# Memory attention of a six-stage decoder: one sequence at a time in f32, or half-sequences staggered in three passes of 16-bit parts

## The chip, the cores and the metric

The kernel runs on one core of a Trainium2 chip. The metric is the device time of one execution in microseconds (us). The times shown are of unprofiled runs; every row below comes from one profiled execution, whose span is a little different. Engines: PE (TensorE), DVE (VectorE), ACT (ScalarE), POOL (GpSimd), SP (SyncE, which issues the DMAs).

## What is computed

A decoder of two layers over x of 8 sequences x 256 rows x 256. Six stages run one after the other, each ending in x = layernorm(x + stage(x)). The change touches the fifth, attention of the rows over 1601 context vectors ("memory tokens") of each sequence:

```python
def _L1_xattn_ref(hidden_states, memory_tokens, memory_mask):
    scale = 1.0 / jnp.sqrt(jnp.asarray(D, hidden_states.dtype))
    scores = jnp.einsum('bsd,bmd->bsm', hidden_states, memory_tokens) * scale
    scores = jnp.where(memory_mask[:, None, :], scores, neg_inf)
    attn = jax.nn.softmax(scores, axis=-1)
    readout = jnp.einsum('bsm,bmd->bsd', attn, memory_tokens)
    return jnp.where(valid_b[:, None, None], readout, jnp.zeros_like(readout))
```

## The kernel before

Each stage opens with fresh SBUF buffers and semaphores and ends with a barrier of all engines, so no work of two stages overlaps. Five engine programs run side by side inside a stage and wait on semaphores; the order on each engine is the order in which the code issues its instructions, by hand. Nothing is scheduled by a tool.

`memory_stage` loops over the 8 sequences. A sequence has ST = 2 half-sequences of P = 128 rows. The 1601 context vectors fall into NC = 4 chunks (512, 512, 512, 65), one PSUM bank each (banks 0 to 3), and into 13 tiles of 128, which go in SLOTS = 4 groups (4, 4, 4, 1) through two PSUM banks (4 and 5). Per sequence:

- SP loads the keys (`ctxT`, 1.6 MB), the values (`ctx`, 1.5 MB), the mask `m8` and the rows `xb`, each into one buffer, as soon as that buffer has been read.
- POOL turns the mask into an addend `am` (128x1601), copies xb to `xr`, and makes the layernorm's rstd (`norm_pool`).
- PE transposes x, makes the scores of both halves, then turns (transposes) the probabilities and mixes them with the values, half by half, all in f32.
- DVE adds the mask and takes the maxima from each score bank, makes the sums' reciprocal, adds the residual (`z`) and normalises (`norm_dve`, the last step of which writes `xo` with two TENSOR_SCALARs, L192).
- ACT copies the transposed x, takes the exponentials (one ACTIVATE over 1601) and copies the turned probabilities out of PSUM.

The PE program of one sequence is `scores(0) scores(1) turn_probs(0) mix(0) turn_probs(1) mix(1)`. The first, `cross` stage of attention already works with 16-bit parts: an f32 tensor is split into hi = f16(x) and lo = f16(x - hi), and a product is taken as hi.hi + hi.lo + lo.hi. Its rows serve below as prices.

Of the kernel before, what the change touches and what calls it, by code (L numbers as in the profile page):

```python
# [18 lines left out]
F16 = mybir.dt.float16  # L19
# [6 lines left out]
P = 128  # L26
B = 8
# [1302 lines left out]
def memory_stage(k, x_in, x_out, ctxT_in, ctx_in, mask_in):  # L1330
# [8 lines left out]
    SCALE = float(D) ** -0.5  # L1339
    G = BANK // P  # L1340
    SLOTS = (ET + G - 1) // G
    NT = ST * SLOTS
    s = Stage(k, "memory", x_in, x_out)
    ctxT, ctx = s.sb("ctxT", [P, DC, E]), s.sb("ctx", [P, ET, D])
    m8 = s.sb("m8", [P, E], U8)
    am = s.sb("am", [P, E])
    any_ = s.sb("any", [P, 1])
    sc = [s.sb(f"sc{n}", [P, E]) for n in range(ST)]
    pT = [s.sb(f"pT{n}", [P, ET, P]) for n in range(ST)]
    mx, nmx, sums, rs = s.sb("mx", [P, ST, NC]), s.sb("nmx", [P, ST]), s.sb("sums", [P, ST]), s.sb("rs", [P, ST])  # L1350
    (ctxT_loaded, ctx_loaded, m_loaded, am_ready, any_ready, sc_ps, sc_read, nmx_ready, exp_done, t_ps, t_ev, o_ps, dve_own) = (
        s.sem(n) for n in ("ctxT_loaded", "ctx_loaded", "m_loaded", "am_ready", "any_ready", "sc_ps", "sc_read", "nmx_ready",
                           "exp_done", "t_ps", "t_ev", "o_ps", "dve_own"))
    TB, OB, XB = (4, 5), 6, 7

    with nc.Block() as block:
        @block.sync
        def _(sp):
            def context(i):
                later = not isinstance(i, int)  # L1360
                if later:
                    sp.wait_ge(am_ready, at(i, 1, 0))
                    sp.wait_ge(any_ready, at(i, 1, 0))
                    s.carry(sp)
                sp.dma_start(m8[:], one(mask_in, i).partition_broadcast(P)).then_inc(m_loaded, 16)
                if later:
                    sp.wait_ge(sc_ps, at(i, NC * ST, 0))
                    s.carry(sp)
                sp.dma_start(ctxT[:], one(ctxT_in, i).rearrange("(c p) e -> p c e", p=P)).then_inc(ctxT_loaded, 16)
                if later:  # L1370
                    sp.wait_ge(o_ps, at(i, ST, 0))
                    s.carry(sp)
                c = one(ctx_in, i)
                sp.dma_start(ctx[:, 0:FULL, :], c[0:FULL * P, :].rearrange("(e p) d -> p e d", p=P))\
                  .then_inc(ctx_loaded, 16)
                sp.dma_start(ctx[0:rows[-1], FULL, :], c[FULL * P:E, :]).then_inc(ctx_loaded, 16)

            s.rows_dma(sp, context)

        @block.gpsimd  # L1380
        def _(pool):
            def slots(i):
                pool.wait_ge(m_loaded, at(i, 16, 16))
                s.carry(pool)
                pool.tensor_scalar(am[:], m8[:], 1.0, 1e30 / SCALE, ALU.subtract, ALU.mult).then_inc(am_ready, 1)

            slots(0)
            with pool.Fori(0, B - 1) as i:
                s.keep_x(pool, i)
                pool.wait_ge(sc_read, at(i, NC * ST, NC * ST))  # L1390
                slots(i + 1)
                s.norm_pool(pool, i)
            s.keep_x(pool, B - 1)
            s.norm_pool(pool, B - 1)

        @block.tensor
        def _(pe):
            with pe.Fori(0, B) as i:
                def scores(st):
                    for c, (e0, w) in enumerate(chunks):  # L1400
                        if st >= 1:
                            pe.wait_ge(sc_read, at(i, NC * ST, NC * (st - 1) + c + 1))
                        for dc in range(DC):
                            last = pe.matmul(ps[:, c, 0:w], s.xT[:, dc, st * P:(st + 1) * P], ctxT[:, dc, e0:e0 + w],
                                             start=dc == 0, stop=dc == DC - 1)
                        last.then_inc(sc_ps, 1)

                def turn_probs(st):
                    pe.wait_ge(exp_done, at(i, ST, st + 1))
                    for j in range(SLOTS):  # L1410
                        n = SLOTS * st + j
                        if n >= 2:
                            pe.wait_ge(t_ev, at(i, NT, n - 1))
                        for e in range(G * j, min(G * j + G, ET)):
                            last = pe.transpose(ps[0:rows[e], TB[n % 2], (e % G) * P:(e % G + 1) * P],
                                                sc[st][:, e * P:e * P + rows[e]], ident[:])
                        last.then_inc(t_ps, 1)

                def mix(st):
                    pe.wait_ge(t_ev, at(i, NT, SLOTS * (st + 1)))  # L1420
                    if st == 0:
                        pe.wait_ge(s.z_made, at(i, 1, 1))
                    for e in range(ET):
                        last = pe.matmul(ps[:, OB, st * D:(st + 1) * D], pT[st][0:rows[e], e, :], ctx[0:rows[e], e, :],
                                         start=e == 0, stop=e == ET - 1)
                    last.then_inc(o_ps, 1)

                s.transpose_x(pe, i, ps[:, XB, :])
                pe.wait_ge(s.xT_ready, at(i, 1, 1))
                pe.wait_ge(ctxT_loaded, at(i, 16, 16))  # L1430
                scores(0)
                scores(1)
                turn_probs(0)
                pe.wait_ge(ctx_loaded, at(i, 32, 32))
                mix(0)
                turn_probs(1)
                mix(1)

        @block.scalar
        def _(act):  # L1440
            with act.Fori(0, B) as i:
                s.copy_xT(act, i, ps[:, XB, :])
                for st in range(ST):
                    act.wait_ge(nmx_ready, at(i, ST, st + 1))
                    act.activation(sc[st][:], sc[st][:], ACT.Exp, bias=nmx[:, st:st + 1], scale=SCALE,
                                   accum_out=sums[:, st:st + 1]).then_inc(exp_done, 1)
                    for j in range(SLOTS):
                        n = SLOTS * st + j
                        act.wait_ge(t_ps, at(i, NT, n + 1))
                        ne = min(G, ET - G * j)  # L1450
                        m = P if ne == G else rows[-1]
                        act.copy(pT[st][0:m, G * j:G * j + ne, :].rearrange("p e s -> p (e s)"),
                                 ps[0:m, TB[n % 2], 0:ne * P]).then_inc(t_ev, 1)

        @block.vector
        def _(dve):
            s.credits(dve)

            def sequence(i, before):
                own = Chain(dve, dve_own, ST + 2, i)  # L1460
                dve.wait_ge(am_ready, at(i, 1, 1))
                for st in range(ST):
                    for c, (e0, w) in enumerate(chunks):
                        dve.wait_ge(sc_ps, at(i, NC * ST, NC * st + c + 1))
                        s.carry(dve)
                        dve.tensor_tensor_reduce(sc[st][:, e0:e0 + w], ps[:, c, 0:w], am[:, e0:e0 + w], 1.0, -3.0e38,
                                                 ALU.add, ALU.max, mx[:, st, c:c + 1]).then_inc(sc_read, 1)
                    dve.wait_ge(sc_read, at(i, NC * ST, NC * st + NC))
                    own(dve.tensor_reduce(nmx[:, st:st + 1], mx[:, st, :], AX_X, ALU.max, negate=True))
                    dve.tensor_scalar(nmx[:, st:st + 1], nmx[:, st:st + 1], SCALE, None, ALU.mult)\  # L1470
                       .then_inc(nmx_ready, 1)
                    if st == 0:
                        s.norm_before(dve, before)
                dve.wait_ge(m_loaded, at(i, 16, 16))
                dve.tensor_reduce(any_[:], m8[:], AX_X, ALU.max).then_inc(any_ready, 1)
                dve.wait_ge(any_ready, at(i, 1, 1))
                dve.wait_ge(exp_done, at(i, ST, ST))
# [12 lines left out]


# [801 lines left out]
```

## Time and profile before

| | us |
|---|---|
| unprofiled runs, median (lowest to highest of 3) | 3813.56 (3813.07 to 3816.24) |
| profiled execution, its own time | 3815.89 |
| its span | 3813.8 |
| memory stage, first DMA issue to last store issue | 3372.11 to 3628.42, so 256.3 |
| mean granted TensorE clock over the run | 0.921 |

The page gives the busy time of each engine over the whole span; the stage has limits of its own, so it is read from a window of its stretch. A granted clock of 1.00 means 2.4 GHz, 0.50 means 1.2 GHz. "Idle before" in a row is the time in which the engine stood still ahead of it, with what released it.

### The profile page before, as it was taken

Reading aid. Unit: us, or ns where it says so; the run is one execution under the profiler, and the core shown is the slowest. Engines: PE = TensorE matmul, PEld = TensorE weight load, DVE = VectorE, ACT = ScalarE, POOL = GpSimd, SP = SyncE. Lnnn points to the kernel's source line nnn. Section 1 sums busy time; section 2 is a strip of 40 time slices with the busy share of each in tenths; the row PEclk is TensorE's granted clock in tenths of the full one; section 3 lists DMA queues with packets and bytes.
Section 4 is the critical chain, followed back from the end, with each engine's and each line's share of the span. In section 5 each row is a group of like instructions: output and inputs, shape, how many; then the busy total and the mean of one; then the engine's idle time right before and its main releaser. Section 6 shows DMA issues by size and latency. Waiting matters only on the chain. (4 is left out here: it accounts for less than half of the span.)

```text
span 3813.8 us, 75081 instructions
## 1 busy us (share of the span) xinstructions
PE 3183.9 (83%) x22244; PEld 2206.7 (58%) x22244; DVE 2512.7 (66%) x7034; ACT 1886.1 (49%) x4247; POOL 1591.0 (42%) x1495
## 2 busy tenths in 40 slices
PE   7689999899898998989989878477777777779975
PEld 6547557466575674755756645354455555446665
DVE  4487687776877778768777623387788788743302
ACT  5455455454554554545545422265556666532233
POOL 0066566565765666656666500033332223312200
PEclk9799999999999999999999989787789888789988
DMA  1326346165362561634616510200000000024321
GB/s 39 123 47 99 71 85 98 49 103 91 64 99 63 89 110 45 100 77 75 99 38 98 87 39 17 90 2 7 7 8 8 8 2 7 5 88 139 111 76 39
DMA packets 605672, 238.35 MB, mean 62 GB/s; under 512 B 546842, under 2 KB 596514, under 8 KB 603554
## 3 DMA queue, kind: packets, MB, share of 16 engines
q1 hardware_dynamic: 605218, 232.96, 29.7%
q8 instruction: 204, 3.34, 0.4%
q14 instruction: 250, 2.05, 0.2%
HBM read 83.91 MB, written 12.58 MB: 25 GB/s over the span
## 5 line engine op out<-in xcount | busy, mean ns | idle before, releaser
L1042 DVE CUSTOM_DVE_ANT_0 cross_sc_sb<-ps,cross_mask_sb 128x512 f32<-128x512 f32 (+1 forms) x1024 | 575.9, 572 | 156.2 <-PE ps L810 134.6
L966 ACT ACTIVATE cross_sc_sb<-cross_sc_sb,cross_nmx_sb 128x1024 f32<-128x1024 f32 (+1 forms) x512 | 494.0, 965 | 319.3 <-DVE cross_nmx_sb L1049 319.3
L856 PE MATMUL ps<-cross_pT_sb,cross_v_hi_sb 128*128 128x256 f16 (+1 forms) x3328 | 598.2, 273 | 20.7 <-DVE cross_pT_sb L1110 16.6
L856 PE MATMUL ps<-cross_pT_sb,cross_v_lo_sb 128*128 128x256 f16 (+1 forms) x1664 | 453.2, 272 | 0.0
L856 PEld LDWEIGHTS ps<-cross_pT_sb,cross_v_hi_sb 128*128 128x128 f16 (+1 forms) x3328 | 313.1, 100 | 122.6 <-DVE cross_pT_sb L1110 25.2
L810 PE MATMUL ps<-cross_kT_hi_sb,cross_qT_hi_sb 128*128 128x512 f16 (+1 forms) x1024 | 345.0, 338 | 9.8 <-DVE cross_mx_sb L1042 9.2
L1110 DVE TENSOR_TENSOR cross_pT_sb<-ps,cross_pT_sb 128x512 f16<-128x512 f32 (+1 forms) x512 | 249.4, 487 | 149.5 <-ACT cross_pT_sb L992 149.4
L810 PE MATMUL ps<-cross_kT_lo_sb,cross_qT_hi_sb 128*128 128x512 f16 (+1 forms) x1024 | 345.9, 338 | 0.0
L810 PE MATMUL ps<-cross_kT_hi_sb,cross_qT_lo_sb 128*128 128x512 f16 (+1 forms) x1024 | 343.7, 337 | 0.0
L746 POOL CAST cross_bq_sb<-cross_sc_sb 128x1024 f16<-128x1024 f32 x256 | 265.3, 1036 | 150.1 <-ACT cross_sc_sb L966 150.1
L992 ACT CAST cross_pT_sb<-ps 128x512 f16<-128x512 f32 (+1 forms) x512 | 212.8, 416 | 174.9 <-PE ps L829 174.6
L736 POOL TENSOR_TENSOR cross_raw_sb<-cross_oT_sb,cross_raw_sb 128x256 f16<-128x256 f32 x128 | 85.7, 670 | 367.5 <-ACT cross_raw_sb L980 367.5
L829 PE MATMUL ps<-ident,cross_sc_sb 128*128 128x128 f32 (+1 forms) x1280 | 229.6, 277 | 11.0 <-DVE cross_pT_sb L1110 6.5
L1816 ACT ACTIVATE rotary_sc_sb<-rotary_sc_sb,rotary_nmx_sb 128x128 f32<-128x128 f32 (+1 forms) x512 | 230.0, 455 | 17.2 <-POOL rotary_nmx_sb L1632 17.2
L946 ACT ACTIVATE cross_sc_sb<-cross_raw_sb 128x512 f32<-128x512 f32 (+1 forms) x168 | 106.0, 631 | 265.8 <-DVE cross_raw_sb L1065 265.8
L829 PEld LDWEIGHTS ps<-ident,cross_sc_sb 128*128 128x128 f32 (+1 forms) x1280 | 159.1, 140 | 111.9 <-DVE cross_pT_sb L1110 67.3
L1669 PE MATMUL ps<-rotary_ident_sb,rotary_split_sb 128*128 128x128 f16 x768 | 79.8, 268 | 145.2 <-POOL rotary_split_sb L1615 87.4
L724 POOL TENSOR_TENSOR cross_rr_sb<-cross_msq_sb,neg_half 128x4 f32<-128x4 f32 x168 | 169.2, 1007 | 75.2 <-DVE cross_msq_sb L1095 52.5
L748 POOL TENSOR_TENSOR cross_xT_sb<-cross_sc_sb,cross_bq_sb 128x1024 f16<-128x1024 f32 x88 | 187.6, 2131 | 7.0
L748 POOL TENSOR_TENSOR cross_bq_sb<-cross_sc_sb,cross_bq_sb 128x1024 f16<-128x1024 f32 x88 | 187.5, 2130 | 7.0
L1632 POOL TENSOR_SCALAR rotary_nmx_sb<-rotary_mx_sb 128x2 f32<-128x2 f32 x256 | 49.1, 192 | 336.2 <-DVE rotary_mx_sb L1933 336.2
L1933 DVE CUSTOM_DVE_ANT_0 rotary_sc_sb<-ps,rotary_cm_sb 128x128 f32<-128x128 f32 (+1 forms) x512 | 160.8, 351 | 41.7 <-PE ps L1678 41.2
(366 smaller groups left out, 8354.9 us busy)
## 6 DMA issues: line engine op xcount, KB each, us to landing
cross_ctxT_sb<-ctxT SPq DMA_DIRECT2D x8, 1601.0 KB, 7.6
memory_ctxT_sb<-ctxT SPq DMA_DIRECT2D x8, 1601.0 KB, 7.6
memory_ctx_sb<-ctx SPq DMA_DIRECT2D x8, 1536.0 KB
cross_bq_sb<-x_bq SPq DMA_DIRECT2D x8, 1024.0 KB, 4.9
cross_pT_sb<-cross_bq_sb SPq DMA_TRANSPOSE x344, 3.1
rows<-gla_xo_sb SPq DMA_DIRECT2D x8, 256.0 KB, 2.1
cross_xb_sb<-rows SPq DMA_DIRECT2D x8, 256.0 KB, 2.8
rows<-cross_xo_sb SPq DMA_DIRECT2D x8, 256.0 KB, 2.3
```

Source lines behind the costliest of these rows:

```text
L724: pool.tensor_tensor(rr[:, j % 3, :], msq[:, j % 2, :], k.neg_half[:, 0:NKV], ALU.pow)\
L746: pool.tensor_copy(hi, p).then_inc(split_hi, 1)
L748: pool.tensor_tensor(lo, p, hi, ALU.subtract).then_inc(split_lo, 1)
L810: last = pe.matmul(bank(SB[x % 3])[:, 0:w], qT[q][:, u, (n % G) * P:(n % G + 1) * P], kT[kk][:, g, e0:e0 + w], start=q + kk == 0, stop=q == 1)
L829: last = pe.transpose(t_bank(x)[0:rows[e], (e % G) * P:(e % G + 1) * P], sc[n % 3][:, e * P:e * P + rows[e]], ident[:])
L856: last = pe.matmul(bank(OB[m % 2])[:, 0:2 * P], v[vv][0:rows[e], e, g * HD:(g + 1) * HD], pT(m % 2, pp, e)[0:rows[e]].rearrange("p g s -> ...
L966: ins = act.activation(piece, piece, ACT.Exp, bias=nmx[:, n % 3:n % 3 + 1], accum_out=sums[:, n, part:part + 1])
L992: act.copy(pT_p[m % 2][0][0:r, G * j - DT:G * j - DT + ne, n % 2, :], t_bank(t_index[n, j])[0:r, 0:ne * P].rearrange("p (e s) -> p e s", e ...
L1042: dve.tensor_tensor_reduce(sc[n % 3][:, e0:e0 + w], bank(SB[x % 3])[:, 0:w], mask[:, st, e0:e0 + w], 1.0, -3.0e38, ALU.add, ALU.max, mx[:, ...
L1110: dve.tensor_tensor(lo, t_bank(t_index[n, j])[0:r, 0:ne * P].rearrange("p (e s) -> p e s", e=ne), hi, ALU.subtract).then_inc(t_dve, 1)
L1816: last = act.activation(part, part, ACT.Exp, bias=nmx[:, n % 4, st:st + 1], scale=SCALE, accum_out=sums[:, n, st:st + 1])
L1933: dve.tensor_tensor_reduce(sc[n % 4][:, a:b], ps[:, n % 3, a:b], cm[:, a:b], 1.0, -3.0e38, ALU.add, ALU.max, mx[:, n % 4, st:st + 1]).then ...
```

## The change

`memory_stage` alone is rewritten; the five other stages and their instructions are as before.

- **Three passes.** Every f32 product becomes three f16 matmuls (`PASSES`). The keys, the values, the transposed x and the turned probabilities are split into hi (ACT) and lo (POOL for keys and values, DVE for x and probabilities).
- **One sequence ahead.** The parts of keys and values have two buffers each, `c_p` and `v_p`. In the loop over half-sequences n (sequence i = n // 2), the keys of sequence i+1 are split in the even half n = 2i and its values in the odd half n = 2i+1. The f32 buffers in which they land, `c_in` and `v_in`, are single.
- **Staggered halves.** Within a half, PE goes through j = 0 to 3 with `scores(n+1, j)`, `mix(n-1, j)`, `turn(n, j)`. ACT and DVE are interleaved alike. The loops over sequences are written out (no Fori).
- The exponential is cut in two (1024 and 577 columns). The test for an all-masked sequence is made from the maximum (`any_`), not by a reduction of the mask. `reciprocal(n)` is made per half, with two TENSOR_TENSORs of two SBUF inputs. x has three buffers and is no longer copied.

The core of the diff, added lines only (the removed ones are the function printed above):

```diff
+            for i in range(B):
+                if i + 1 < B:
+                    sp.wait_ge(c_ready, NC * (i + 1))
+                    keys(i + 1)
+                    sp.wait_ge(v_ready, SLOTS * (i + 1))
+                    values(i + 1)
+                if i + 2 < B:
+                    sp.wait_ge(am_ready, i + 1)
+                    mask(i + 2)
+                    if i >= 1:
+                        sp.wait_ge(s.z_made, ST * i)
+                    load(i + 2)
+                if i >= 1:
+                    s.store_x(sp, i - 1)
...
         @block.gpsimd
...
+            for n in range(NH):
+                i, st = divmod(n, ST)
+                if st == 0 and i + 1 < B:
+                    slots(i + 1)
+                for j in range(SLOTS):
+                    if i + 1 < B:
+                        if st == 0:
+                            keys_lo(i + 1, j)
+                        else:
+                            values_lo(i + 1, j)
+                if st == 1 and i >= 1:
+                    s.norm_pool(pool, i - 1)
...
         @block.tensor
...
+            def mix(n, j):
+                i, st = divmod(n, ST)
+                pe.wait_ge(t_lo, index[n, j] + 1)
+                pe.wait_ge(v_ready, SLOTS * i + j + 1)
+                if n >= 2 and j == 0:
+                    pe.wait_ge(s.z_made, n)
...
+            for n in range(NH):
+                i, st = divmod(n, ST)
+                for j in range(SLOTS):
+                    if n + 1 < NH:
+                        scores(n + 1, j)
+                    if n >= 1:
+                        mix(n - 1, j)
+                    turn(n, j)
+                if st == 0 and i + 1 < B:
+                    turn_x(i + 1)
...
         @block.vector
...
+            def reciprocal(n):
...
+                dve.tensor_scalar(any_[:, x], mxn[:, x], -1e30, None, ALU.is_gt)
+                dve.wait_ge(exp_done, 2 * n + 2)
+                dve.tensor_tensor(rs[:, x], sums[:, n % 2, 0:1], sums[:, n % 2, 1:2], ALU.add).then_inc(sums_made, 1)
+                dve.wait_ge(sums_made, n + 1)
+                own(dve.reciprocal(rs[:, x], rs[:, x]))
+                own(dve.tensor_tensor(rs[:, x], rs[:, x], any_[:, x], ALU.mult))
...
+            for n in range(NH):
+                i, st = divmod(n, ST)
+                if n >= 2:
+                    residual(n - 2)
+                if st == 1 and i >= 1:
+                    statistics(i - 1)
+                for j in range(SLOTS):
+                    if n + 1 < NH:
+                        maxima(n + 1, j)
+                    probs_lo(n, j)
+                    if j == 0:
+                        reciprocal(n)
+                if st == 0 and i + 1 < B:
+                    x_lo(i + 1)
+                if st == 1 and i >= 1:
+                    normalised(i - 1)
```

Three places where the order changes. First SP's queue in the loop of before (the body of one Fori turn): the mask, keys and values of the next sequence are issued ahead of the store.

```order
L117 DMA memory_xb_sb<-rows 128x2x256
L1365 REGISTER_ALU
L1365 DMA memory_m_sb<-kept 128x1601
L1367 REGISTER_ALU
L1369 ISA
L1369 DMA memory_ctxT_sb<-ctxT 128x2x1601
L1371 REGISTER_ALU
L1374 DMA memory_ctx_sb<-ctx 128x12x256
L1376 ISA
L1376 DMA memory_ctx_sb<-ctx 65x256
L121 ISA
L121 DMA rows<-memory_xo_sb 128x2x256
```

The same queue after, with buffer numbers in the names, from the store of sequence i-1 on (`c_in` takes the keys, `v_in` the values):

```order
L121 DMA rows_5<-memory_xo_sb 128x2x256
L1385 DMA memory_c_in_sb<-ctxT 128x2x1601
L1392 DMA memory_v_in_sb<-ctx 128x12x256
L1394 DMA memory_v_in_sb<-ctx 65x256
L1388 DMA memory_m80_sb<-kept 128x1601
L1382 DMA memory_xr_sb<-rows_4 128x2x256
L121 DMA rows_5<-memory_xo_sb 128x2x256
L1385 DMA memory_c_in_sb<-ctxT 128x2x1601
```

The keys of sequence i+2 now stand behind the store of sequence i-1, and that store waits for the end of half 2i+1.

Second, POOL after, in one full turn (L1425 makes `am`, L1431 the keys' lo parts, L1438 the values', L200 the rstd):

```order
L1438 TENSOR_TENSOR memory_v_lo_sb<-memory_v_in_sb,memory_v_hi_sb 65x256
L200 TENSOR_TENSOR memory_rstd_sb<-memory_ve_sb,neg_half 128x2
L1425 TENSOR_SCALAR memory_am_sb<-memory_m_sb 128x1601
L1431 TENSOR_TENSOR memory_c_lo_sb<-memory_c_in_sb,memory_c_hi_sb 128x2x512 x3
L1431 TENSOR_TENSOR memory_c_lo_sb<-memory_c_in_sb,memory_c_hi_sb 128x2x65
L1438 TENSOR_TENSOR memory_v_lo_sb<-memory_v_in_sb,memory_v_hi_sb 128x1024 x3
```

In the loop of before POOL has COPY (L142), TENSOR_SCALAR (L1385, am) and TENSOR_TENSOR (L200, rstd), in this order. Now the mask's addend stands right behind the rstd, and eight subtractions are new.

Third, ACT after, in an even half: each piece of the next keys (L1547) stands ahead of a piece of this half's probabilities (L1574); L1539 is the transposed x.

```order
L1547 CAST memory_c_hi_sb<-memory_c_in_sb 128x2x512
L1574 CAST memory_pT_hi_sb<-ps 128x512
L1547 CAST memory_c_hi_sb<-memory_c_in_sb 128x2x512
L1574 CAST memory_pT_hi_sb<-ps 128x512
L1547 CAST memory_c_hi_sb<-memory_c_in_sb 128x2x512
L1574 CAST memory_pT_hi_sb<-ps 128x512
L1547 CAST memory_c_hi_sb<-memory_c_in_sb 128x2x65
L1574 CAST memory_pT_hi_sb<-ps 65x128
L1539 CAST memory_xT_hi_sb<-ps 128x512
L1564 ACTIVATE memory_sc_sb,memory_sums_sb<-memory_sc_sb,memory_nmx_sb 128x1024
```

Before, ACT had in this place only L1445 and L1452, the exponential and the copies of the probabilities; now a piece of keys that has not landed holds up the probabilities behind it.

## Rows read from the trace of the kernel before

**Rows 1.** Window of the memory stage: us, busy time per engine, PEclk, DMA share, GB/s.

```profile
3372.10:3628.40 256.30, 217.80 (x912) 149.25 (x912) 79.75 (x256) 60.54 (x104) 55.34 (x24) 0.96 0.39 124
```

**Rows 2.** Timeline, memory stage: start us, us, engine, line, operation [idle before <-releaser].

```profile
3447.40 0.88 DVE L1484 SCALAR_TENSOR_TENSOR memory_z_sb<-ps,memory_rs_sb,memory_xr_sb 128x256 f32<-128x256 f32 x2 [12.50 <-PE ps L1424]
...
3448.37 11.41 PE L1404 MATMUL ps<-memory_ctxT_sb,memory_xT_sb 128*128 128x512 f32 x32 [0.68 <-ACT memory_xT_sb L158]
...
3624.52 0.88 DVE L1484 SCALAR_TENSOR_TENSOR memory_z_sb<-ps,memory_rs_sb,memory_xr_sb 128x256 f32<-128x256 f32 x2 [12.50 <-PE ps L1424]
...
3628.42 0.39 SPq L121 DMA_DIRECT2D rows<-memory_xo_sb  x1
```

**Rows 3.** Timeline of PE in the cross stage, at full clock, f16 matmuls back to back.

```profile
1013.21 0.60 PE L829 MATMUL ps<-ident,cross_sc_sb 128*128 128x128 f32 x4
1013.65 0.38 PE L810 MATMUL ps<-cross_kT_hi_sb,cross_qT_hi_sb 128*128 128x512 f16 x1
...
1014.08 0.38 PE L810 MATMUL ps<-cross_kT_hi_sb,cross_qT_lo_sb 128*128 128x512 f16 x1
...
1014.41 0.19 PE L810 MATMUL ps<-cross_kT_hi_sb,cross_qT_hi_sb 128*128 128x65 f16 x1
1014.44 0.20 PE L810 MATMUL ps<-cross_kT_lo_sb,cross_qT_hi_sb 128*128 128x65 f16 x1
...
1021.11 0.38 PE L856 MATMUL ps<-cross_pT_sb,cross_v_hi_sb 128*128 128x256 f16 x2
...
1021.43 0.38 PE L856 MATMUL ps<-cross_pT_sb,cross_v_hi_sb 128*128 128x256 f16 x2
```

**Rows 4.** Groups of the cross stage by form: count | busy us, mean ns | idle before.

```profile
L966 ACT ACTIVATE cross_sc_sb<-cross_sc_sb,cross_nmx_sb 128x1024 f32<-128x1024 f32 x256 | 294.4, 1150 | 319.3 <-DVE cross_nmx_sb L1049 319.3
L748 POOL TENSOR_TENSOR cross_xT_sb<-cross_sc_sb,cross_bq_sb 128x1024 f16<-128x1024 f32 x88 | 187.6, 2131 | 7.0
L1110 DVE TENSOR_TENSOR cross_pT_sb<-ps,cross_pT_sb 128x512 f16<-128x512 f32 x256 | 177.1, 692 | 141.9 <-ACT cross_pT_sb L992 141.9
L992 ACT CAST cross_pT_sb<-ps 128x512 f16<-128x512 f32 x256 | 148.9, 582 | 170.7 <-PE ps L829 170.5
L980 ACT CAST cross_raw_sb<-cross_oT_sb 128x256 f16<-128x256 f32 x128 | 51.9, 405 | 72.7 <-DVE cross_oT_sb L1126 72.7
L929 ACT CAST cross_pT_sb<-cross_ctxT_sb 128x1024 f16<-128x1024 f32 x24 | 25.1, 1047 | 20.2 <-issue 16.1 <-DVE cross_vbias_sb L1020 4.1
```

**Rows 5.** The mask's addend on POOL (ns min/median/max), and the keys' DMA (KB, us to landing).

```profile
L1385 POOL TENSOR_SCALAR memory_am_sb<-memory_m_sb x8: 5622/5628/5637, 3376.8 to 3585.5; 128x1601 f32<-128x1601 uint8 x8
memory_ctxT_sb<-ctxT SPq DMA_DIRECT2D x8, 1601.0 KB, 7.6
```

**Rows 6.** Timelines: POOL and DVE instructions that overlap; last, one form's durations.

```profile
1039.85 2.13 POOL L748 TENSOR_TENSOR cross_bq_sb<-cross_sc_sb,cross_bq_sb 128x1024 f16<-128x1024 f32 x1
1041.02 0.98 DVE L1118 TENSOR_TENSOR cross_rsum_sb<-cross_sums_sb 128x2 f32<-128x2 f32 x1
...
2589.30 1.26 POOL L144 TENSOR_TENSOR rotary_xr_sb<-rotary_xb_sb,rotary_bo_sb 128x512 f32<-128x512 f32 x1
...
L1118 DVE TENSOR_TENSOR cross_rsum_sb<-cross_sums_sb x128: 146/980/1159, 272.2 to 2173.3; 128x2 f32<-128x2 f32 x128
L192 DVE TENSOR_SCALAR rotary_xo_sb<-rotary_z_sb,rotary_mv_sb,rotary_rstd_sb x16: 401/410/1255, 2589.5 to 3368.3; 128x256 f32<-128x256 f32 x16
```

**Rows 7.** Cross stage: four transposes, then windows in the columns of rows 1.

```profile
1005.90 1.06 PE L798 MATMUL ps<-ident,cross_sc_sb 128*128 128x128 f32 x4
1002.00:1004.00 2.00, 0.44 (x4) 0.33 (x4) 1.87 (x5) 1.49 (x3) 1.74 (x3) 1.00 0.00 0
1004.00:1006.00 2.00, 1.67 (x8) 0.89 (x9) 0.80 (x3) 0.69 (x1) 1.71 (x2) 0.74 0.00 0
1006.00:1008.00 2.00, 2.00 (x8) 1.15 (x8) 1.35 (x4) 0.69 (x1) 0.00 (x0) 0.50 0.00 0
1008.00:1010.00 2.00, 1.92 (x11) 0.72 (x10) 1.92 (x7) 0.00 (x0) 0.00 (x0) 0.90 0.00 0
```

More of the change, by code:

```diff
@@ L1341, in memory_stage @@
     SLOTS = (ET + G - 1) // G
-    NT = ST * SLOTS
-    s = Stage(k, "memory", x_in, x_out)
[L1344 to L1353, printed above, removed]
@@ L1354, in memory_stage @@
-    TB, OB, XB = (4, 5), 6, 7
+    NH = B * ST
+    PASSES = ((0, 0), (0, 1), (1, 0))
+    P_LIFT = 15 * math.log(2.0)
+    CUT = 2 * BANK
+    slot_tiles = lambda j: min(G, ET - G * j)
+    slot_rows = lambda j: P if slot_tiles(j) == G else rows[-1]
+    s = Stage(k, "memory", x_in, x_out)
+    xin = [s.xb, s.xr, s.sb("xc", [P, ST, D])]
+    c_in, v_in = s.sb("c_in", [P, DC, E]), s.sb("v_in", [P, ET, D])
+    c_p = [[s.sb(f"c{n}_{part}", [P, DC, E], F16) for part in ("hi", "lo")] for n in range(2)]
@@ L1356, in memory_stage @@
+    TB, OB = (4, 5), (6, 7)
+    order = [("x", 0)]
+    for n in range(NH):
+        order += [(n, j) for j in range(SLOTS)]
+        if n % ST == 0 and n // ST + 1 < B:
+            order.append(("x", n // ST + 1))
+    index = {what: x for x, what in enumerate(order)}
+    t_bank = lambda x: ps[:, TB[x % 2], :]
+    pieces = [(G * j, min(G * j + G, ET)) for j in range(SLOTS)]
     with nc.Block() as block:
@@ new lines, in _ @@
+            load(0)
+            keys(0)
+            mask(0)
+            values(0)
+            load(1)
+            mask(1)
+            for i in range(B):
[12 more added lines that the diff above has]
+                    s.store_x(sp, i - 1)
@@ L1380, in _ @@
+            s.store_x(sp, B - 1)
+            sp.wait_ge(s.xo_stored, 16 * (B + 1))
         @block.gpsimd
@@ L1397, in _ @@
         def _(pe):
[L1398 to L1425, printed above, removed]
-                    last.then_inc(o_ps, 1)
[L1428 to L1437, printed above, removed]
@@ new lines, in scores @@
+            def scores(n, c):
+                i, st = divmod(n, ST)
+                e0, w = chunks[c]
+                if st == 0:
+                    if c == 0:
+                        pe.wait_ge(t_lo, index["x", i] + 1)
+                    pe.wait_ge(c_ready, NC * i + c + 1)
+                if n >= 1:
+                    pe.wait_ge(sc_read, NC * (n - 1) + c + 1)
+                for dc in range(DC):
+                    for lp, rp in PASSES:
+                        last = pe.matmul(ps[:, c, 0:w], xT_p[i % 2][lp][:, dc, st * P:(st + 1) * P],
+                                         c_p[i % 2][rp][:, dc, e0:e0 + w], start=dc + lp + rp == 0,
+                                         stop=dc == DC - 1 and lp == 1)
+                last.then_inc(sc_ps, 1)
@@ L1439, in _, with x_hi @@
         @block.scalar
         def _(act):
[L1441 to L1453, printed above, removed]
+            def x_hi(i):
+                x = index["x", i]
+                act.wait_ge(t_ps, x + 1)
+                if i >= 2:
+                    act.wait_ge(sc_ps, NC * ST * (i - 1))
+                act.copy(xT_p[i % 2][0][:].rearrange("p c s -> p (c s)"), t_bank(x)).then_inc(t_hi, 1)
@@ new lines, in normalised @@
+            def normalised(i):
+                dve.wait_ge(s.rstd_ready, i + 1)
+                dve.wait_ge(s.xo_stored, 16 * (i + 1))
+                for st in range(ST):
+                    last = dve.tensor_scalar(s.xo[:, st, :], s.z[:, st, :], s.mv[:, st, 0:1], s.rstd[:, st:st + 1],
+                                             ALU.subtract, ALU.mult)
+                last.then_inc(s.xo_ready, 1)
+            dve.sem_inc(s.xo_stored, 16)
+            x_lo(0)
+            for c in range(NC):
+                maxima(0, c)
@@ L1489, in memory_stage @@
+            residual(NH - 2)
+            residual(NH - 1)
+            statistics(B - 1)
+            normalised(B - 1)
     s.close()
```

236 lines of the change are left out of this document (181 added, 55 removed).

## The prediction, made before the result was known

> **What bounds the stage now.** I read the window of the stage first [rows 1]: 256.3 us, in which PE is busy 217.8 and the next engine, DVE, 79.8; the clock is 0.96. Then the timeline [rows 2]: from the z of one sequence to that of the sixth after it 3624.52 - 3447.40 = 177.12, so 29.52 us a sequence. Its scores alone are 11.41, and PE stood still for a handover of 0.68 ahead of them, while DVE had waited 12.5 us for PE at each z. So f32 matmuls set the pace and everything else hides behind them; 8 x 29.5 = 236, and 20 us are the stage's start and end (the last 3.9 of them from the last z to the last store).
>
> **What PE gains.** Start to start in the cross stage at full clock [rows 3]: two f16 matmuls of 512 columns 0.43, three of 256 columns 0.32, one of 65 columns 0.03, four f32 transposes 0.44. A half then costs 18 x 0.215 + 6 x 0.03 = 4.1 for scores, 39 x 0.108 = 4.2 for mixing, 1.4 for turning: 9.7, so 19.9 us a sequence with x, against 217.8 / 8 = 27.2 busy now [rows 1]. Were PE still the bound, with some 3 us of handovers a sequence, the stage would shrink by over 40 us.
>
> **What the others get.** By the rows of the nearest operations [rows 4, 5], small ones estimated from them: POOL a sequence am 5.63, six subtractions of 1024 columns at 2.13, two small ones near 0.4 and 0.7, rstd 0.7: 20.2, as much as PE. ACT: two exponentials at 2.1 (1.15 + 0.78 and its accumulator reads), six splits at 1.05, two small at 0.3 and 0.4, probabilities 2 x (3 x 0.58 + 0.25), x 0.58: 15.7. DVE about 16. None alone exceeds 21; the order decides.
>
> **The loop that I expect to bind.** SP issues the keys of the next sequence only after the store of an earlier one, which waits for that one's `normalised`, the last thing DVE does in an odd half. ACT wants these keys right after the exponentials of the even half that follows, ahead of its own probabilities. The keys take 7.6 us to land [rows 5], so every sequence from the fourth on pays for a DMA that "one sequence ahead" was to hide. I follow one turn from the issue of the keys (0):
>
> - 7.6 landed; ACT splits piece 0 (1.0), copies the probabilities (0.58), DVE takes their low part (0.65 pitch) and handovers of 0.05: 10.0. PE has 7.4 of work in this time (the rest of three groups of scores and mixing) and then waits for the bank that this DVE step frees.
> - DVE's `reciprocal`: two tiny TENSOR_TENSORs of two SBUF inputs. Such a one (L1118) takes 0.15 when POOL rests and typically 0.98 when it works; the one shown ends at 1042.00, POOL's at 1041.98 [rows 6]. POOL now starts its run of 2.13 us subtractions at 8.8, so the first waits until 10.95 and the second until 13.1: free at 13.15, not 10.75. (The probabilities' copy is L992's row, the low part L1110's, the split L929's, the subtraction L748's [rows 4].)
> - Two more maxima and two low parts at 0.65: 15.8. Then PE turns x (1.06 at the low clock [rows 7]), ACT 0.62, DVE 0.7: 18.3. Only now can PE start the scores that open the odd half, since they need this x.
> - Odd half on PE up to the end of the third turn: 3 x (1.29 + 1.30) + 2 x 0.44 + 0.60 = 9.25. Ahead of it PE did nearly nothing for 8 us. After such a stretch the clock fell to 0.50 and came back about 3.7 us into dense work [rows 7]; at half speed that loses 1.85. So 29.4.
> - ACT copies those probabilities (0.63) and splits the last piece of values (0.40), POOL subtracts (0.70) and makes rstd (0.75): 31.9.
> - POOL's next instruction is am, 5.63 us, and nothing holds it back. DVE's two TENSOR_SCALARs of `normalised` run against it. In rotary this pair met POOL's L144: 0.40 us became 1.26 [rows 6]. So they wait until 37.5, end at 38.0 (0.48 beyond POOL's end in the row), and the store's issue and the keys' behind it take 0.67 (two issues near the 0.39 of the store's row [rows 2], partly overlapped): 38.7.
>
> So 38.7 us a turn against 29.5. By the Trainium skill ("SBUF — State Buffer", Who interferes with whom) a VectorE instruction with two SBUF inputs, or in a two-port mode as tensor_scalar can be, and a GpSimd one share a port pair, and the second to issue blocks fully; this trace agrees, with 0.98 for 0.15. By that rule the two waits stand as I priced them; without it the turn would be 30.7.
>
> **The sum.** From the stage's first issue: keys and rows landed at 9 to 10 (estimated from the 7.6 us of the keys alone), the mask now behind them; am to 15.6; POOL's keys of sequence 0 to 22.5 and values to 29.7; am again to 35.4, keys of sequence 1 to 42.3. PE starts the second half at 42.8 (low clock), the values of sequence 1 end at 55.7, am at 61.3, the fourth half starts at 68.6, the values end at 80.5, rstd 81.2, am 86.9; the keys of sequence 3 are issued at 88. Four turns: 243. A fifth without am behind rstd (no mask is left): 33.1, 276. The last two halves and the last layernorm: half 14 and its maxima 9.0, exponential 1.3, mixing and turning 5.2, last parts 0.8, `normalised` and residual 1.4, mixing 4.2 and handover, then 3.9 as now: 25.9. Sum 301.9 against 256.3: +45.6. Against its own time of 3815.9 the profiled execution would become 3861.5; the median of before is 2.3 lower, so 3859.
>
> **Bounds.** The wait behind am lies between 0 and 5.6 a turn (the rotary pair waited for all that POOL had left); I take the whole, for the same pair in the same order behind the same rstd. The two of `reciprocal`: between 0 and 2.4; I take 2.4, as L1118's median is a wait. The clock: 0 to 1.85, and up to 5 if it stays low also in the front part; I take 1.85. Landing: 7.4 to 8.3 with what else moves, 0.7 a turn. The start, priced by one chain, may be 8 us off either way. Written-out code must be fetched; the cross stage's long bodies show no such wait for PE, so nothing, with a few us for the upper end.
>
> **Rivals.**
> - *DVE's pair gets in ahead of am* (it must start within what separates the end of rstd from am's first read; L144 started before the pair in rotary). Five waits of 5.6 fall away: 3859 - 28 = 3831. Chance 0.17. The same Trainium skill section makes the order of issue decide; by it this needs DVE first, and the sum would be this 3831.
> - *No port wait at all and a full clock*: turn 10.0, then 10.75, 13.4, x at 15.4, 24.7, 27.1, 28.7. The start shrinks to 75. Then 75 + 5 x 28.7 + 25.9 = 244, so -12: 3801, faster by 0.3%. It decides for faster where a turn takes less than about 29, since with the start at 75 (256.3 - 75 - 25.9) / 5 = 31 is no change. For it speaks only that POOL's spans are rough. Chance 0.11.
> - *PE stays the bound*, the keys' wait being covered: 23 us a sequence, some -41: 3772. Against it stands SP's order, in which no keys can be early. Chance 0.03.
> - *Worse than summed*: the clock low through most of each turn, or instruction fetch in the gaps, 3 to 5 more a turn: 3875 to 3885. Chance 0.10.
> - The main case 0.55; the rest, 0.04, falls between, at no change.
>
> **How the numbers follow.** The likeliest is 3859. Its own range is 3845 to 3872; with the DVE-first case and most of the worse one it is 3820 to 3880. What a measurement of this kernel can tell from no change is about 0.2%, 7.6 us. Slower by more: 0.55 + 0.17 + 0.10 = 0.82. Faster: 0.11 + 0.03, less 0.02 for a version of the second rival that saves under 7.6 us, so 0.12. Within: 0.04 + 0.02 = 0.06.
>
> **What would show it.** In the profile after: the stage near 300 us; keys issued straight behind a store, ACT idle for about 5 us for their DMA in each even half; `reciprocal`'s TENSOR_TENSORs of 0.8 us and more; the first L1668 (`xo`) about 5 us long under am; a granted clock in the stage well under 0.96 (some 0.8). Wrong would be: xo in 0.4 us beside am (then 3831), keys issued in the middle of an odd half, or PE busy over 85% of the stage.

## The result, and the profile after

| | before | after |
|---|---|---|
| unprofiled runs, median | 3813.68 us (16 runs) | 3823.9 us (3817.53 to 3834.4, 16 runs) |
| span of the profiled execution | 3813.8 | 3825.1 |
| memory stage, first DMA issue to last store issue | 256.3 | 276.1 |
| granted clock in the stage | 0.96 | 0.83 |

The ratio to before is 1.0033, with a 95% interval of 1.0024 to 1.0042: slower by 0.33% (the two medians themselves differ by 10.2 us, 0.27%), where I had forecast 1.2%. A repetition on another chip (below) gave 1.0046 [1.0032, 1.0060].

Window of the stage, after, in the columns of [rows 1]:

```profile
3364.00:3640.00 276.00, 193.52 (x1248) 127.81 (x1248) 148.78 (x368) 115.55 (x200) 127.14 (x80) 0.83 0.35 116
```

Against [rows 1] PE gives back 24 us of 217.8 and still stands still for 82 of 276; DVE has nearly doubled, and some of that is waiting inside instructions, as will be seen. Next SP's timeline of the stage: every key load from the fourth on stands 0.43 behind a store, as the order said.

```profile
3363.86 0.39 SPq L1382 DMA_DIRECT2D memory_xb_sb<-rows  x1
3364.30 0.46 SPq L1385 DMA_DIRECT2D memory_c_in_sb<-ctxT  x1
...
3442.25 0.39 SPq L121 DMA_DIRECT2D rows<-memory_xo_sb  x1
3442.68 0.47 SPq L1385 DMA_DIRECT2D memory_c_in_sb<-ctxT  x1
...
3476.29 0.47 SPq L1385 DMA_DIRECT2D memory_c_in_sb<-ctxT  x1
...
3510.82 0.47 SPq L1385 DMA_DIRECT2D memory_c_in_sb<-ctxT  x1
...
3578.61 0.47 SPq L1385 DMA_DIRECT2D memory_c_in_sb<-ctxT  x1
3610.88 29.45 SPq L121 DMA_DIRECT2D rows<-memory_xo_sb  x3
```

These rows cut the stage into three parts. From the first issue to the keys of sequence 3: 3442.68 - 3363.86 = 78.8. Four turns: 3578.61 - 3442.68 = 135.9, 34.0 each. From there to the last store's issue (3610.88 + 29.45 - 0.39 = 3639.94): 61.3. Forecast were 88, 155 and 33.1 + 25.9 = 59.0.

The timeline of one turn after, with its zero at 3476.29:

```profile
3484.57 1.05 ACT L1547 CAST memory_c_hi_sb<-memory_c_in_sb 128x1024 f16<-128x1024 f32 x1 [9.14 <-DMA memory_c_in_sb<-ctxT]
3485.52 0.58 ACT L1574 CAST memory_pT_hi_sb<-ps 128x512 f16<-128x512 f32 x1
3485.70 6.68 POOL L1431 TENSOR_TENSOR memory_c_lo_sb<-memory_c_in_sb,memory_c_hi_sb 128x1024 f16<-128x1024 f32 x4 [10.33 <-ACT memory_c_hi_sb L1547]
...
3486.13 0.69 DVE L1627 TENSOR_TENSOR memory_pT_lo_sb<-ps,memory_pT_hi_sb 128x512 f16<-128x512 f32 x1 [9.10 <-ACT memory_pT_hi_sb L1574]
...
3486.80 1.05 DVE L1639 TENSOR_TENSOR memory_rs_sb<-memory_sums_sb 128x1 f32<-128x1 f32 x1
...
3486.97 0.63 PE L1498 MATMUL ps<-ident,memory_sc_sb 128*128 128x128 f32 x4 [2.84 <-DVE memory_pT_lo_sb L1627]
...
3488.08 1.85 DVE L1642 TENSOR_TENSOR memory_rs_sb<-memory_rs_sb,memory_any_sb 128x1 f32<-128x1 f32 x1
...
3492.62 1.09 PE L1472 MATMUL ps<-ident,memory_xr_sb 128*128 128x128 f32 x4 [0.82 <-DVE memory_pT_lo_sb L1627]
...
3495.11 0.61 PE L1487 MATMUL ps<-memory_c_hi_sb,memory_xT_hi_sb 128*128 128x512 f16 x1 [1.40 <-DVE memory_xT_lo_sb L1602]
...
3507.69 0.70 POOL L200 TENSOR_TENSOR memory_rstd_sb<-memory_ve_sb,neg_half 128x2 f32<-128x2 f32 x1
...
3508.37 1.53 POOL L1425 TENSOR_SCALAR memory_am_sb<-memory_m_sb 128x1601 f32<-128x1601 uint8 x1
3508.42 1.94 DVE L1668 TENSOR_SCALAR memory_xo_sb<-memory_z_sb,memory_mv_sb,memory_rstd_sb 128x256 f32<-128x256 f32 x2 [0.30 <-POOL memory_rstd_sb L200]
...
3510.39 0.39 SPq L121 DMA_DIRECT2D rows<-memory_xo_sb  x1
```

| mark in the turn | forecast | measured |
|---|---|---|
| keys landed, ACT starts on piece 0 | 7.6 | 8.28 |
| `reciprocal` done (3488.08 + 1.85) | 13.15 | 13.64 |
| scores of the odd half start | 18.3 | 18.82 |
| rstd done, `am` starts | 31.9 | 32.08 |
| xo done (3508.42 + 1.94) | 38.0 | 34.07 |
| next keys issued | 38.7 | 34.53 |

Up to rstd each mark comes 0.2 to 0.7 us later than forecast. Then xo is done 3.9 us earlier than forecast, by one instruction: `am` takes 1.53, not 5.63 [rows 5]. All eight do:

```profile
L1425 POOL TENSOR_SCALAR memory_am_sb<-memory_m_sb x8: 1525/1528/1541, 3372.8 to 3576.2; 128x1601 f32<-128x1601 uint8 x8
```

In the two kernels this line reads alike in the order (TENSOR_SCALAR, one input of 128x1601, same output), and I carried its price over. Its arithmetic is written otherwise:

```diff
-pool.tensor_scalar(am[:], m8[:], 1.0, 1e30 / SCALE, ALU.subtract, ALU.mult)
+pool.tensor_scalar(am[i % 2][:], m8[i % 2][:], 1e30 / SCALE, -1e30 / SCALE, ALU.mult, ALU.add)
```

### The profile page after: what moved, and what is told of

It is laid out like the page before. It is cut to its first block and busy times, and to the rows that moved or that the text cites. A ratio compares the mean times of both kernels' runs of the same rounds, so it can differ in the third digit from the quotient of the medians.

```text
span 3825.1 us, 75566 instructions
## 1 busy us (share of the span) xinstructions
PE 3148.7 (82%) x22580; PEld 2176.5 (57%) x22580; DVE 2580.0 (67%) x7146; ACT 1939.0 (51%) x4343; POOL 1663.2 (43%) x1551
```

## The experiments

Ratios are to the kernel before, run on the same chip, with 95% intervals; one number after another is from the first DMA issue to the keys of sequence 3 (start), mean of the four turns, and the rest of the stage to the last store's issue (end). The two measurements of the changed kernel lie 0.13% apart, 5 us, so a difference of medians to it (3823.9 throughout) is no finer than that; their stages lie within 2.1 us. The edits that move the keys' issue also move the marks between start, turns and end; there the stage compares best.

| run | median us | ratio | start | turn | end | stage |
|---|---|---|---|---|---|---|
| after | 3823.9 | 1.0033 [1.0024, 1.0042] | 78.8 | 34.0 | 61.3 | 276.1 |
| after, repeated | 3830.11 | 1.0046 [1.0032, 1.0060] | 78.7 | 33.9 | 59.7 | 274.0 |
| after, `am` in the old form | 3844.6 | 1.0087 [1.0074, 1.0101] | 82.6 | 37.5 | 60.7 | 293.5 |
| before, `am` in the new form | 3810.27 | 0.9998 [0.9989, 1.0007] | | | | 258.3 |
| store behind the keys | 3801.12 | 0.9971 [0.9959, 0.9982] | 63.7 | 28.6 | 69.9 | 247.9 |
| one-input `reciprocal` | 3806.23 | 0.9989 [0.9980, 0.9998] | 70.9 | 30.8 | 58.3 | 252.5 |
| clock kept up | 3823.52 | 1.0026 [1.0017, 1.0036] | 79.0 | 32.3 | 58.2 | 266.2 |
| clock kept up, repeated | 3821.06 | 1.0028 [1.0019, 1.0037] | 78.8 | 32.2 | 58.4 | 266.0 |
| store and `reciprocal` | 3794.32 | 0.9957 [0.9943, 0.9971] | 57.6 | 27.9 | 69.9 | 239.1 |
| `am` later | 3816.76 | 1.0014 [1.0006, 1.0023] | 73.8 | 32.2 | 60.1 | 262.9 |
| all four edits | 3766.56 | 0.9887 [0.9870, 0.9904] | 57.2 | 23.9 | 58.2 | 211.0 |
| all four, `am` in the old form | 3766.82 | 0.9876 [0.9860, 0.9892] | 63.7 | 24.0 | 55.0 | 214.5 |

**The addend's form, alone in each kernel.** The changed kernel with the old form, and the kernel before with the new one:

```diff
-pool.tensor_scalar(am[i % 2][:], m8[i % 2][:], 1e30 / SCALE, -1e30 / SCALE, ALU.mult, ALU.add)
+pool.tensor_scalar(am[i % 2][:], m8[i % 2][:], 1.0, 1e30 / SCALE, ALU.subtract, ALU.mult)
```

> The changed kernel, with the mask's addend made in the form of before (subtract 1, then multiply) in place of the new form (multiply, then add). Theory A: my turn of 38.7 us was wrong in one term only, am, which takes 1.53 us in the new form and not the 5.63 of the old one. Then with the old form am takes 5.6 us again, the first xo instruction waits up to 5.7 us under it, and a turn (from one issue of keys to the next) grows from 34.1 to 34.1 + 4.1 = 38.2 us; with five turns and the three am at the start the stage grows by 25 to 33 us, so 3849 to 3857. Rival B: the wait of xo is not what passes am's length on, and the time stays within 5 us of the changed kernel's 3824.

> The kernel before, with the mask's addend in the new form (multiply, then add). Theory A: the form alone makes am 1.5 us instead of 5.6; in the kernel before am lies beside PE's work, so the time stays within 0.1% of before. Rival B: am's shorter time in the changed kernel comes from its surroundings, and am stays at 5.6 us here.

POOL and DVE at the end of a turn of the changed kernel with the old form, and all eight `am` of the kernel before with the new one:

```profile
3518.37 5.63 POOL L1425 TENSOR_SCALAR memory_am_sb<-memory_m_sb 128x1601 f32<-128x1601 uint8 x1
3518.42 6.04 DVE L1668 TENSOR_SCALAR memory_xo_sb<-memory_z_sb,memory_mv_sb,memory_rstd_sb 128x256 f32<-128x256 f32 x2 [0.32 <-POOL memory_rstd_sb L200]
```

```profile
L1385 POOL TENSOR_SCALAR memory_am_sb<-memory_m_sb x8: 1531/1537/1542, 3369.1 to 3579.4; 128x1601 f32<-128x1601 uint8 x8
```

The form alone makes the duration, in either kernel: subtract and multiply 5.63, multiply and add 1.53. In both turns shown xo starts 0.05 behind `am` and is done 0.46 behind its end (3518.42 + 6.04 - 3524.00, and 3508.42 + 1.94 - 3509.90). So the wait that I described is there and whole; its length is what was forecast wrong. With the forecast's own price the changed kernel takes 20.7 us more, 3844.6, and its stage 17.4 more (293.5 for 276.1). That is less than the 3849 to 3857 of theory A: the turns grew by 3.5 us each, and the start by 3.8 only; there an instruction of DVE that stood 5.79 us now stands 1.86 (L1639, below). In the kernel before, the same 4.1 us make no difference: there DVE waits 12.5 us for PE at each z [rows 2], so PE's f32 work covers them.

**Store behind the keys.** SP issues the keys of the next sequence first, and the store of an earlier one after them. This takes the store out of the loop and leaves all else:

```diff
             for i in range(B):
+                if i >= 2:
+                    s.store_x(sp, i - 2)
                 if i + 1 < B:
                     sp.wait_ge(c_ready, NC * (i + 1))
                     keys(i + 1)
...
-                if i >= 1:
-                    s.store_x(sp, i - 1)
...
+            s.store_x(sp, B - 2)
             s.store_x(sp, B - 1)
```

> The changed kernel with one move in SP's queue: the store of sequence i-2 stands behind the keys of i+1, not ahead of them. Theory A: the keys' DMA of 8.3 us is on the path of every turn, since it waits for the store. Moved, it lands in the odd half before; ACT no longer waits 9 us, the granted clock of the stage rises from 0.84 to 0.95 or more, a turn falls from 34.1 to about 27 us, and the time to about 3787, under the kernel before. Rival B: the split of the keys was late for another reason (POOL behind with the low parts), and a turn stays above 32 us.

The turn came out as expected, 27.5 from the second on (the first, still filling, 31.65). The total came out 14 us above what was expected, and the granted clock of the stage rose to 0.87 only, where 0.95 was expected. The start fell to 63.7 and the end grew from 61.3 to 69.9, since the keys are now issued earlier against the work that they belong to; together the two lost 6.5 us, the four turns 21.6. Against the changed kernel this version is 23 us faster, and faster than before by 0.3%. PE's waits over the four turns, after and then with the store moved (us in total, times, longest):

```profile
PE ps L1498 <- DVE memory_pT_lo_sb L1627: 16.4, 6, 3.2
PE ps L1510 <- DVE memory_z_sb L1649: 12.5, 4, 3.1
PE ps L1487 <- DVE memory_xT_lo_sb L1602: 5.6, 4, 1.4
PE ps L1472 <- DVE memory_pT_lo_sb L1627: 3.7, 4, 1.0
```

```profile
PE ps L1512 <- DVE memory_z_sb L1651: 12.5, 4, 3.1
PE ps L1489 <- DVE memory_xT_lo_sb L1604: 5.6, 4, 1.4
PE ps L1474 <- DVE memory_pT_lo_sb L1629: 3.5, 4, 0.9
```

The 16.4 us for the probabilities' low part are gone. They were not the keys' alone: of the two such waits in the turn shown, the one of 2.84 stood behind ACT's wait for the keys and the one of 3.21 also behind DVE's `reciprocal`, and with `reciprocal` changed alone (the next run) 7.4 of the 16.4 are left. What is left longest is a wait that I had not priced: PE's mixing waits for z of the half before, and DVE makes z behind xo, that is behind `am`: 3.1 us a turn. In the changed kernel it was there too, but ended 0.3 us behind the issue of the keys (3511.10 for 3510.82), in the shadow of their landing.

**`reciprocal` with one SBUF input each.** The second operand is handed over as the scalar of a TENSOR_SCALAR:

```diff
-dve.tensor_tensor(rs[:, x], sums[:, n % 2, 0:1], sums[:, n % 2, 1:2], ALU.add).then_inc(sums_made, 1)
+dve.tensor_scalar(rs[:, x], sums[:, n % 2, 0:1], sums[:, n % 2, 1:2], None, ALU.add).then_inc(sums_made, 1)
...
-own(dve.tensor_tensor(rs[:, x], rs[:, x], any_[:, x], ALU.mult))
+own(dve.tensor_scalar(rs[:, x], rs[:, x], any_[:, x], None, ALU.mult))
```

> The changed kernel with the two TENSOR_TENSORs of reciprocal turned into TENSOR_SCALARs of one element, whose second operand is a per-partition scalar. Theory A: DVE no longer waits there for POOL's 2.13 us subtractions; both take 0.15 us, DVE is free 2.6 us earlier in the even half, and a turn falls by 2.4 us, so five turns and the first two sequences by 12 to 17 us: 3807 to 3812, about the kernel before. Rival B: the landing of the keys and ACT set the even half, DVE has slack there, and the time falls by under 4 us.

The form's durations (ns min/median/max), the same line after and in this run:

```profile
L1642 DVE TENSOR_TENSOR memory_rs_sb<-memory_rs_sb,memory_any_sb x16: 158/1854/2093, 3396.2 to 3625.8; 128x1 f32<-128x1 f32 x16
```

```profile
L1642 DVE TENSOR_SCALAR memory_rs_sb<-memory_rs_sb,memory_any_sb x16: 214/214/215, 3393.6 to 3604.9; 128x1 f32<-128x1 f32 x16
```

No wait is left in any of sixteen, beside the same subtractions on POOL. The turn falls by 3.1, where I had priced the waits at 2.4, and the start by 7.9, from 78.8 to 70.9. Most of that is one instruction, the first of `reciprocal` in the first half, here in the changed kernel:

```profile
3389.30 6.67 POOL L1431 TENSOR_TENSOR memory_c_lo_sb<-memory_c_in_sb,memory_c_hi_sb 128x1024 f16<-128x1024 f32 x4
3390.19 5.79 DVE L1639 TENSOR_TENSOR memory_rs_sb<-memory_sums_sb 128x1 f32<-128x1 f32 x1
```

It did not wait for the one subtraction that was running (2.13 us) alone: it ended with the last of the four (3395.98 and 3395.97). The repeated run has it at 5.66, the version with the store moved at 5.97. The forecast had no such term. The median falls by 17.7: two instructions on a single column cost more than the 10.2 by which the median had grown.

**Clock kept up.** `fill` issues extra matmuls into columns that nobody reads, so that PE stands idle less; the output stays the same:

```diff
+            def fill(n, count):
...
+                for _ in range(count):
+                    pe.matmul(ps[:, OB[0], D:2 * D], v_p[i % 2][0][:, 0, 0:P], v_p[i % 2][0][:, 0, :], start=True,
+                              stop=True)
...
+                cold = st == 0 and i + 1 < B and i >= 2
                 for j in range(SLOTS):
...
+                    if cold and j >= 2:
+                        fill(n, 24)
                     turn(n, j)
+                if cold:
+                    fill(n, 6)
                 if st == 0 and i + 1 < B:
                     turn_x(i + 1)
+                if cold:
+                    fill(n, 12)
```

> The changed kernel with 66 extra f16 matmuls of 256 columns in each even half from sequence 2 to 6 (24 ahead of two turns, 6 ahead of turning x, 12 behind it), into columns of PSUM that nobody reads; the output is unchanged. They fill gaps in which PE stands idle. Theory A (the granted clock falls in PE's idle stretch of the even half, and the turn pays for it at the start of the odd half): the granted clock of the turn goes from about 0.84 to 0.95 and more, the turn loses 1.5 to 2 us of its 34.0, and five turns make about 3824 - 9 = 3815. Theory B (the clock's fall costs nothing, since ACT, POOL and DVE set the odd half too): clock up, turn still 34.0, 3824. Theory C (the extra matmuls get in the way): turn over 34.5, above 3827.

> The changed kernel without any edit, as the yardstick for the next one on the same chip. The clock run gained 9.8 us inside the stage in its profile (turn 32.3 for 34.0), but its median, 3823.5, was that of the changed kernel on another chip, 3823.9. Theory A (the two medians cannot be told apart finer than some 5 us across chips, and the gain in the stage is real): this run and the next differ by 6 to 10 us in their medians. Theory B (the extra work costs elsewhere what it gives in the stage): they differ by less than 3.

> The changed kernel with the 66 extra matmuls in each even half from sequence 2 to 6, once more, beside the changed kernel. Theory A: stage again 270 for 280, turn 32.2, median 6 to 10 below that of the changed kernel. Theory B: the stage is shorter in the profile, the medians are within 3.

Stretches of the turn at 3476.29 after, then a whole turn of the repeated run, in the columns of [rows 1]:

```profile
3486.00:3488.00 2.00, 1.03 (x13) 0.86 (x13) 1.84 (x4) 2.00 (x4) 2.00 (x2) 1.00 0.92 271
...
3490.00:3492.00 2.00, 0.48 (x1) 0.18 (x1) 2.00 (x6) 0.17 (x1) 2.00 (x2) 0.50 0.00 0
...
3496.00:3498.00 2.00, 2.00 (x7) 0.84 (x6) 0.65 (x4) 1.16 (x3) 0.76 (x1) 0.50 0.42 131
3498.00:3500.00 2.00, 2.00 (x17) 1.64 (x16) 0.70 (x2) 0.00 (x0) 1.36 (x1) 0.88 0.00 0
```

```profile
3474.95:3506.97 32.02, 28.81 (x222) 21.86 (x222) 19.28 (x47) 14.48 (x25) 15.93 (x10) 0.95 0.38 126
```

After, the clock is at 0.50 when PE opens the odd half at 3495.11, and back in the slice from 3498. With PE kept busy it stays up (0.95 over the turn for 0.85), and the turn loses 1.7: the forecast had 1.85 for it. The first run left this open, as its median, 3823.5, was theory B's and equalled that of the changed kernel on another chip; side by side on one chip the two differ by 9.0 us. The intervals of these two ratios still overlap a little; the stages do not, 276.1 and 274.0 without the extra work, 266.2 and 266.0 with it.

**Store and `reciprocal` together.**

> The changed kernel with the store of x behind the next keys and with one-input instructions in reciprocal. Apart they gave turns of 27.5 (3801.1) and 30.9 (3806.2). Theory A (with the keys' wait gone the chain through the half's probabilities still runs through reciprocal, which still took 2.1 us there): turn 25.5 to 26, so 3801 less 8 to 10 for the turns and 2 for the halves outside them, about 3790. Theory B (with the keys' wait gone, reciprocal lies beside PE's work): turn 27.5, 3801. If both simply added: 3801 + 3806 - 3824 = 3783.

Theory B for the turn, which stays 27.5 (27.9 with its first), but not for the total: it is 6.8 us below the store alone. In the stage it gains 8.8, of which 6.1 at the start, 57.6 for 63.7, where the wait of 5.97 in the first `reciprocal` is gone, and 2.7 in the first turn. With the keys early, DVE's waits in `reciprocal` lie beside PE's work; two gains of 23 and 18 give 30 together, not 41.

**The addend later.** One edit takes `am` from behind rstd to behind the keys' first low part:

```diff
             for n in range(NH):
                 i, st = divmod(n, ST)
-                if st == 0 and i + 1 < B:
-                    slots(i + 1)
                 for j in range(SLOTS):
                     if i + 1 < B:
                         if st == 0:
                             keys_lo(i + 1, j)
+                            if j == 0:
+                                slots(i + 1)
```

> The changed kernel with one edit: the mask's addend of the next sequence is made behind the first low part of the keys instead of right behind rstd. Theory A (xo waits for the addend, 1.53 less 0.4, once in each turn, and the store and the keys' issue wait with it): turn 34.0 - 1.1 = 32.9, total 3824 - 6 = 3818. Theory B (the addend in its new place delays the low parts of the keys and with them reciprocal by the same 1.5 us): turn 34.0 to 34.4, total 3824 to 3826.

All xo of this run, with the longest at 0.416 us for 1.62:

```profile
L1668 DVE TENSOR_SCALAR memory_xo_sb<-memory_z_sb,memory_mv_sb,memory_rstd_sb x16: 401/409/416, 3433.2 to 3623.1; 128x256 f32<-128x256 f32 x16
```

Theory A, and somewhat more than it said: the turn lost 1.7 for 1.1, and the ratio to before went from 1.0033 and 1.0046 to 1.0014. The start lost 5.0 as well: with `am` between POOL's subtractions the long L1639 of the start is down from 5.79 to 1.05, and the median of L1642 from 1.85 to 1.26. So moving `am` shortened the waits of `reciprocal` too.

**All four edits.** The three above, and `pe.wait_ge(s.z_made, n)` in `mix` made `n - 1`: its PSUM bank was last read by the z of two halves ago, and z of the last half is not needed.

> The changed kernel with four edits: store behind the next keys, one-input instructions in reciprocal, the mask's addend behind the first low part of the keys (so not beside xo), and mixing that waits only for the z of two halves ago instead of the last. In the store run PE still stood 3.1 us a turn for z, which waited behind xo. Theory A (these waits are what is left above PE's work of 22.2): turn 23 to 24, total 3775 to 3783. Theory B (POOL at 16 to 18 busy and ACT now hand over to each other and set the turn): turn 25 to 26, total 3786 to 3792, no better than with two edits.

> The version with four edits, and the mask's addend in the form of before (subtract, multiply; 5.63 for 1.53 us). Here it stands behind the first low part of the keys, beside nothing that waits for the port. Theory A (POOL, 15.9 busy of 23.9 a turn, has room, so 4.1 more cost little: what the addend costs depends on who waits beside it): turn 24 to 25.5, 3767 to 3775. Theory B (the low parts of the keys come later by 4.1 us, and the scores of the next sequence with them): turn 28, 3766.6 + 5 x 4.1 + 2 = 3789.

Window of four turns with all four edits, PE's waits in them, and `am` of the last version:

```profile
3421.03:3516.71 95.68, 86.59 (x625) 60.06 (x624) 56.44 (x186) 57.49 (x101) 63.68 (x40) 0.95 0.51 169
```

```profile
PE ps L1489 <- DVE memory_xT_lo_sb L1604: 5.6, 4, 1.4
PE ps L1474 <- DVE memory_pT_lo_sb L1629: 3.5, 4, 0.9
```

```profile
L1427 POOL TENSOR_SCALAR memory_am_sb<-memory_m_sb x8: 5622/5627/5639, 3381.2 to 3545.9; 128x1601 f32<-128x1601 uint8 x8
```

A turn is 23.9 us, PE is busy 86.6 of 95.7, and the kernel takes 3766.56, 1.1% less than before: the best version here, and close to the 3772 of the rival in which PE is the bound. That rival was no description of the changed kernel, but of what its three passes can give. The last run's median is within 0.3 us of it, though on another chip, with an `am` of 5.63; its stage is 3.5 longer (214.5 for 211.0), 6.5 more at the start and 3.2 less at the end. What cost the changed kernel 3.5 us in each turn costs next to nothing there (24.0 for 23.9), where POOL is busy 20.0 of 24.0 us a turn (15.9 with the new form) and xo, 0.42 at most, doesn't stand behind it.

## Why the prediction was off by 35 us

The direction, the binding loop and its order were right; the size was not. The step that failed is "POOL's next instruction is am, 5.63 us": a term of 5.6 a turn, which measured 1.5. I had taken the duration from [rows 5], a row of the same operation, shape and types, without comparing the two ALU operations in the code.

Inside the stage I forecast 45.6 us more and the profile shows 19.8 (276.1 less 256.3), so 25.8 of the 35 lie there and 9.3 outside it.

- **The addend: 17.4 of the 25.8.** The stage with the old form is 293.5 for 276.1; by medians the form makes 20.7 (3844.6 less 3823.9).
- **The rest of the stage: 8.4.** With the old form the stage is 293.5 where I summed 301.9: the start 82.6 for 88 (a single chain priced it too long, within the 8 us I allowed), the turns 37.5 for 38.7, the end 60.7 for 59.0.
- **Outside the stage: 9.3.** In the profiled execution of before the last store of the stage ahead of this one is issued at 3368.8, after at 3360.6, with the same code. With only the addend's form changed in the kernel before, and so again the same code up to there, it was 3360.3. In the ten other profiles it lies between 3357.3 and 3369.2. These 8.2 are therefore of the executions that were profiled, not of the change; for the medians no such split is on record. The repeated run came out 20.5 us above its kernel before (3830.11 and 3809.63), near the 19.8 by which the stage grew.
- **The keys' wait: right.** Loads straight behind the stores, and ACT idle for them, 7.8 to 9.1 us in each of the five waits from sequence 3 on. I had said about 5 us each; they are longer, as ACT has nothing left to do from the exponentials on. Moving the store gave back 23 us.
- **`reciprocal`: right in the turn, a little small; missed at the start.** Durations of 1.05 and 1.85 in the turn shown, 2.6 above their free cost, for 2.4. The 5.79 us of the first half were in no term; the start as a whole was priced too long all the same.
- **xo against `am`: the mechanism right.** xo never got ahead; the rival in which it does gave 3831, nearer to the result than my forecast, but for a reason that the rows refute. By the Trainium skill ("SBUF — State Buffer", Who interferes with whom) the second to issue waits for the whole instruction of the first; the trace agrees for xo, 1.62 behind an `am` of 1.53 and 5.73 behind one of 5.63, but not for the L1639 of the start, which waited on through the next three instructions of POOL.
- **The clock: right.** 0.83 in the stage, for "some 0.8"; 1.7 a turn, for 1.85.
- **The sign for the stage:** near 300 was said, 276.1 came; the first xo was to be about 5 us long and was 1.62, which lies nearer to the 0.4 named as wrong.
- **Missing:** PE's wait for z behind xo, 3.1 a turn. The keys' landing covers it in the changed kernel, so the sum did not suffer; it came to bind once the store was moved.

## What to carry to other kernels

Before a duration is carried from one kernel to another, compare the instruction's ALU operations too, not only its name, shape and types: here the same TENSOR_SCALAR went from 5.63 to 1.53 us. Then ask of each instruction on POOL who on DVE starts just behind it, and of each load what stands ahead of it in its queue; a store placed behind the next loads was worth 23 us, and two TENSOR_TENSORs of one column 18. Faster arithmetic on PE shows only when these are gone: the change as written lost 0.3%, and with four edits to order and form it wins 1.1%.

## What the runs showed of the hardware

- POOL's TENSOR_SCALAR from uint8 to f32, 128x1601: 5.63 us as subtract and multiply, 1.53 as multiply and add (24 instances of the slow form, more of the other, none between them). Why was not tried: which of the two operations is the dear one stays open.
- A DVE instruction on one column with two SBUF inputs took 2.09 us beside POOL's TENSOR_TENSOR, and in the first half-sequence of five of the runs 5.66 to 5.97, beside a row of four of them; alone it takes 0.15. The same sum with the second operand as a scalar took 0.20 to 0.21 in each of the 64 instances. Why it waits for one instruction of POOL in the turns and for several at the start stays open.
- Which TENSOR_SCALARs of DVE wait for POOL goes by width in what these runs show. xo, 256 columns, does (5.73 at most); the one-column ones of `reciprocal` do not. Two columns are enough: in the last version DVE's step ahead of rstd falls beside POOL's subtractions in most turns, and takes 1.97 for 0.17. This step takes constants and a strided input, where xo takes scalars from SBUF and a dense one, so width is the likeliest reading and not a tested one:

```profile
L1664 DVE TENSOR_SCALAR memory_ve_sb<-memory_mv_sb x8: 169/1967/1979, 3433.8 to 3585.3; 128x2 f32<-128x2 f32 x8
```
- 3,360 us of identical code end up to 12 us apart in the 13 profiled executions (3357.3 to 3369.2), so a change of a stage is read inside the stage, and its total from many runs.
